# Separate per-engine orders, idle matmuls, and a reordered routed feed-forward in a two-layer attention kernel

**Trace summary.** The page is one execution under the profiler, slowest core; times in us unless marked ns, Lnnn a source line. Parts: engine busy times, 40 slices in busy tenths (PEclk is TensorE's granted clock), DMA queues, the critical chain, the costliest instruction groups (busy, mean ns, idle before and its releaser), DMA issues.

```text
span 159.4 us, 2351 instructions; the slowest of 8 cores (153.3 to 159.4 us)
## 1 busy us (share of the span) xinstructions
PE 130.8 (82%) x813; PEld 95.4 (60%) x813; DVE 88.5 (56%) x290; ACT 71.8 (45%) x145; POOL 59.9 (38%) x84
## 2 busy tenths in 40 slices
PE   0379997668578999969869899999983398999993
PEld 0164543556437876743456688989982275777772
DVE  0396558764787198974896519030325475345452
ACT  3010322644343035544787489977835176322210
POOL 3124404689677025551809103874201134400000
PEclk9999999999955699995978999999999558999999
DMA  6897998000000000000000000000000000000000
GB/s 113 267 291 263 345 304 322 5 4 0 2 1 0 0 0 4 2 2 0 0 0 4 0 0 0 4 0 0 0 4 0 0 0 0 0 6 2 0 0 33
DMA packets 2092, 7.89 MB, mean 49 GB/s; under 512 B 544, under 2 KB 1104, under 8 KB 1696
## 3 DMA queue, kind: packets, MB, share of 16 engines
q1 hardware_dynamic: 1744, 7.64, 14.7%
q10 hardware_dynamic: 336, 0.10, 0.3%
HBM read 7.61 MB, written 0.13 MB: 49 GB/s over the span
## 4 chain that ended last, share of the span: by engine, by line
PE 58%; DVE 24%; issue 5%; POOL 5%; DMA 3%; ACT 3%; SPq 1%; DVEq 0%; POOLq 0%
PE PS L631 8%; PE PS L500 7%; PE PS L739 7%; PE PS L442 4%; PE PS L444 4%; PE PS L443 4%; DVE s_X L1257 4%; DMA s_X<-x 3%; DVE s_nrm L1163 3%; DVE s_stat L1148 3%; PE PS L685 2%; PE PS L733 2%; PE PS L431 2%; PE PS L437 2%; PE PS L686 2%
## 5 line engine op out<-in xcount | busy, mean ns | idle before, releaser
L978 POOL TENSOR_TENSOR s_rstd<-s_ve,s_mhalf 128x2 f32<-128x2 f32 x14 | 10.0, 711 | 30.8 <-DVE s_ve L1158 30.7
L880 ACT ACTIVATE s_pr<-PS,s_shift,s_rnk 128x256 f32<-128x256 f32 x32 | 16.2, 559 | 4.0 <-PE PS L686 4.0
L631 PEld LDWEIGHTS PS<-s_vt,s_pr 128*128 128x128 f32 x128 | 15.8, 191 | 1.0 <-issue 0.2
L631 PE MATMUL PS<-s_vt,s_pr 128*128 128x65 f32 x128 | 16.4, 271 | 0.0
L816 ACT ACTIVATE s_er<-PS,s_slab 128x256 f32<-128x256 f32 x16 | 7.5, 471 | 12.0 <-PE PS L444 12.0
L903 ACT ACTIVATE s_er<-PS 128x256 f32<-128x256 f32 x17 | 6.5, 384 | 14.3 <-PE PS L444 13.4
L587 PE MATMUL PS<-s_slab,s_er 128*128 128x128 f32 x64 | 12.0, 313 | 0.0
L739 PE MATMUL PS<-s_slab,s_pr 128*128 128x128 f32 x68 | 11.8, 299 | 0.0
L993 POOL TENSOR_TENSOR s_nnk<-s_ssk,s_mhalf 128x8 f32<-128x8 f32 x4 | 6.7, 1668 | 12.4 <-DVE s_ssk L1285 12.3
L442 PE MATMUL PS<-s_xh,s_gbuf 128*128 128x256 f16 x34 | 10.5, 308 | 0.0
L443 PE MATMUL PS<-s_xl,s_gbuf 128*128 128x256 f16 x34 | 10.5, 308 | 0.0
(11 more groups left out here) (234 smaller groups left out, 317.9 us busy)
## 6 DMA issues: line engine op xcount, KB each, us to landing
s_gbuf<-slab SPq DMA_DIRECT2D x1, 2176.0 KB, 18.4
s_slab<-slab SPq DMA_DIRECT2D x1, 1360.0 KB, 21.5
s_slab<-slab SPq DMA_DIRECT2D x1, 1024.0 KB, 12.5
s_slab<-slab SPq DMA_DIRECT2D x1, 768.0 KB, 8.9
s_RW<-rows SPq DMA_DIRECT2D x1, 532.0 KB, 6.4
s_slab<-slab SPq DMA_DIRECT2D x1, 516.0 KB, 10.1
s_slab<-slab SPq DMA_DIRECT2D x1, 404.0 KB, 5.0
s_X<-x SPq DMA_DIRECT2D x2, 128.0 KB, 4.1
```

Of the source, the lines that this page charges most:

```text
L631: last = mm(PV[g][t][:, h % HG * DV:(h % HG + 1) * DV], both(pr[:, n % SLOTS, :], j)[:, tile(t)], vt[:, 2 * kp + j, h, :], start=False, st ...
L880: last = nc.scalar.activation(both(pr[:, k % SLOTS, :], j), both(SIM[SIM_BANK[k]], j), ACT.Exp, bias=shift[:, :], scale=rnk[:, hf, t, hd:h ...
L978: g.tensor_tensor(rstd[:, s, :], ve[:, s, :], mhalf[:, 0:NT], ALU.pow).then_inc(rstd_ready[s], 1)
```

**Timings so far.**

| | before |
|---|---|
| time, median of 2 runs | 160.29 us (159.54 to 161.05) |
| time of the profiled execution | 161.19 us |
| its span, slowest of 8 cores (core 2) | 159.4 us |
| spans of the 8 cores | 153.3 to 159.4 us |
| TensorE matmul (PE) busy | 130.8 us, 82% |
| TensorE weight loads (PEld) busy | 95.4 us, 60% |
| VectorE (DVE) / ScalarE (ACT) / GpSimd (POOL) busy | 88.5 / 71.8 / 59.9 us |

**Reference program.**

```python
x = x + _L0_xattn_ref(_layernorm(x), ctx, ...)   # fold, norm, 8-head attention onto 32 context rows, norm,
                                                 # relu(x @ lin1.T + b) @ lin2.T, norm
x = x + _L0_ffn_ref(_layernorm(x), ...)          # 8 experts, top 2, all computed, weighted by combine
x = x + _L1_xattn_ref(ctx, _layernorm(x), mask, ...)   # 8 heads of 64 over 32 context + 512 rows, norm
x = x + _L1_ffn_ref(x, ...)
```

```python
scores = jax.nn.sigmoid(xf @ gate_weight.T)              # 32 experts
sfc = scores + e_score_correction_bias                   # 8 groups of 4: best 4 groups, then top 6 experts
tw = take(scores, topk_idx); tw = tw / (tw.sum(-1) + 1e-20) * 2.5
def expert_step(acc, (gu, dn, c)):                       # each expert 64 wide
    return acc + c[:, None] * (silu(xf @ gu[:I].T) * (xf @ gu[I:].T) @ dn.T)
out = sum over experts + (silu(xf @ shared_gate.T) * (xf @ shared_up.T)) @ shared_down.T
_layernorm: (x - mean) / sqrt(var + 1e-5)
```

**Change tried.** The one list becomes four, one for each engine. TensorE's has a new step, "idle", of 24, 4, 4 and 24 products of a zeroed tile. The norms' constant is a third triple of statistics (mean 0, variance sum 128 times the constant) that the aggregation takes in, so the adding instruction goes; the second norm of a doubled norm is folded into a constant. The contracted sides of 16 and 64 rows (expert bias, routing weights, bias rows) are padded with zeros to 128. In the last block the shared expert becomes plane 0 and its down product is added on its own; the weights go into the gated plane in place, unnormalised and scaled, and the row's 1/sum is applied at the end; the down products of planes 1 to 14 have the down weights stationary and the 256 rows moving, into a transposed sum that is turned back, and only planes 15 and 16 keep the former form; the routing loses its copies of the top values. The first row of constants and the transposed context get early transfers of their own, and the output leaves in two transfers. The core of the diff:

```diff
-    other.v_rows late.attn/6 set.split/9 other.k_turn/0 other.k_turn/1 late.attn/7 late.attn/8 late.attn/9
+TURNED_PLANES = 14
...
+PE_ORDER = """
+    set.idle/24/6 own.x_turn set.fold_w set.fold_bias own.fold set.context_kv set.idle/4/3 other.x_turn
+    set.query_keys other.fold own.n1_turn own.scores set.value_out other.n1_turn
+    set.ctx_turn other.scores set.idle/4/0 own.probs_turn own.ca other.probs_turn other.ca set.ctx_rows1 own.n2_turn own.lin1
+    set.ctx_turn1 own.lin2 other.n2_turn other.lin1 own.y_turn own.gate0 own.hidden/0 own.hidden/1 other.lin2 own.out/0
+    own.hidden/2 own.out/1 own.hidden/3 own.out/2 own.hidden/4 own.out/3 own.hidden/5 own.out/4 other.y_turn
...
+    late.attn/12 late.attn/13 late.attn/14 late.attn/15 late.attn/16 late.attn/17 late.wo_first late.attn/18
+    late.wo set.idle/24/5 late.z_turn late.route late.gate_up/0 late.gate_up/1 late.gate_up/2 late.shared late.gate_up/3
+    late.gate_up/4 late.gate_up/5 late.gate_up/6
+    late.comb1_turn late.gate_up/7 late.weights/1 late.weights/2 late.down/1 late.weights/3
+    late.down/2 late.gate_up/8 late.weights/4 late.down/3 late.weights/5 late.down/4 late.gate_up/9 late.weights/6
+    late.down/5 late.weights/7 late.gate_up/10 late.down/6 late.weights/8 late.gate_up/11 late.down/7
+    late.weights/9 late.gate_up/12 late.down/8 late.weights/10 late.gate_up/13 late.down/9 late.weights/11
+    late.gate_up/14 late.down/10 late.weights/12 late.gate_up/15 late.down/11 late.weights/13 late.gate_up/16 late.down/12
+    late.weights/14 late.down/13 late.weights/15 late.down/14 late.weights/16 late.down/15 late.turn_back late.down/16
+"""
...
-        stat = sb("stat", [P, 3, NT, 6])
+        stat, stat2 = sb("stat", [P, 3, NT, 9]), sb("stat2", [P, 2, NT, 9])
         mv = sb("mv", [P, 3, NT, 2])
-        ve, rstd = sb("ve", [P, 3, NT]), sb("rstd", [P, 3, NT])
+        rstd = sb("rstd", [P, 3, NT])
         xh, xl = sb("xh", [P, 3, SH], F16), sb("xl", [P, 3, SH], F16)
...
-            if p == EP:
+            if p == 0:
                 return piece16(len(PIECES) - 1, part)[:, which * P:(which + 1) * P]
-            per = PIECE // P
-            return piece16(FIRST_G + 2 * (p // per) + which, part)[:, p % per * P:(p % per + 1) * P]
+            per, e = PIECE // P, p - 1
+            return piece16(FIRST_G + 2 * (e // per) + which, part)[:, e % per * P:(e % per + 1) * P]
...
-        b2p, b2_low = sb("b2p", [PARTS * E0, P], F16), sb("b2_low", [PARTS * E0, P], F16)
-        sel0 = sb("sel0", [PARTS * E0, E0 * P], F16)
-        sel1 = sb("sel1", [PARTS * E1, EP * P], F16)
+        b2p, b2_low = sb("b2p", [P, P], F16), sb("b2_low", [PARTS * E0, P], F16)
+        sel0 = sb("sel0", [P, E0 * P], F16)
+        sel1 = sb("sel1", [P, EP * P], F16)
...
-        fu = slab[IN_E][:, 0:FU_SLOTS * SH].rearrange("p (k t) -> p k t", t=SH)
+        slots = [slab[IN_E][:, k * SH:(k + 1) * SH] for k in range(8)]
+        slots += [hT[:, k // FC, k % FC, :] for k in range(2 * FC)] + [kf[:, 0, 0:SH]]
...
-                if name == "fold_w":
+            def set_up(name, count=0, at=0):
+                if name == "idle":
+
+                    for _ in range(count):
+                        mm(PS[:, at, 0:SH], still[:, 0:P], still[:, :], start=True, stop=True)
+                elif name == "fold_w":
...
+                elif name == "weights":
+                    if k == 1:
+                        pe.wait_ge(combT_ready, 1)
+                    if k >= 3:
+                        pe.wait_ge(act_ready, k - 2)
+                    mm(one(WEIGHT_PS[k % 2]), sel1[:, tile(k - 1)], comb1T[:, :], start=True, stop=True)\
+                        .then_inc(w1_psum, 1)
+                elif name == "shared":
+                    pe.wait_ge(*gated_plane(0))
+                    for t in range(NT):
+                        last = mm(SHARED_PS[:, tile(t)], slots[0][:, tile(t)], W("sh_downT"), start=True, stop=True)
+                    last.then_inc(prod_psum[LATE], 1)
                 elif name == "down":
 
-                    if k < EP:
-                        if k == 0:
-                            pe.wait_ge(combT_ready, 1)
-                        if k >= 2:
-                            pe.wait_ge(act_ready, k - 1)
-                        mm(one(WEIGHT_PS[k % 2]), sel1[:, tile(k)], comb1T[:, :], start=True, stop=True)\
-                            .then_inc(w1_psum, 1)
-                    p = k - 1
-                    if p >= 0:
-                        pe.wait_ge(act_ready, p + 1)
+                    pe.wait_ge(act_ready, k)
+                    if k <= TURNED_PLANES:
+                        last = mm(FFN_T, W("downT", k - 1), slots[k], start=(k == 1), stop=(k == TURNED_PLANES))
+                        if k == TURNED_PLANES:
+                            last.then_inc(ffn_psum, 1)
+                    else:
                         for t in range(NT):
-                            last = mm(FFN_PS[:, tile(t)], fa[:, p % 3, tile(t)],
-                                      W("downT", p) if p < EP else W("sh_downT"),
-                                      start=(p + t == 0), stop=(p == PLANES - 1 and t == NT - 1))
-                        last.then_inc(ffn_psum, 1)
-
-            for stream, step in ORDER:
+                            last = mm(FFN_PS[t], slots[k][:, tile(t)], W("downT", k - 1),
+                                      start=(k == TURNED_PLANES + 1), stop=(k == EP))
+                            if k == EP:
+                                last.then_inc(ffn_psum, 1)
+                elif name == "turn_back":
+                    pe.wait_ge(ffnT_copied, 1)
+                    for t in range(NT):
+                        mm(FFN_PS[t], ffnT[:, tile(t)], ident, start=False, stop=False)
...
+                elif name == "score_low":
+                    pool.wait_ge(sig_ready, 1)
+                    then(g.tensor_scalar(scor_up[:, :, :], scor[:, :, :], CS, 1.0, ALU.mult, ALU.mult))
+                    pool.wait_ge(high_done, len(HIGH_ORDER) + 1)
+                    g.tensor_tensor(scorp[:, 1, :, :], scor_up[:, :, :], scorp[:, 0, :, :], ALU.subtract)\
+                        .then_inc(score_parts, 1)
...
-                    dve.wait_ge(ctx_in_sb, 32)
-                    then(v.bn_stats(cstat[:, :], ctx_rows[:, :]))
-                    then(v.bn_aggr(cmv[:, :], cstat[:, :]))
-                    v.tensor_scalar(cve[:, :], cmv[:, 1:2], EPS, None, ALU.add).then_inc(ctx_stats, 1)
+                    dve.wait_ge(ctx_in_sb, 16)
+                    then(v.bn_stats(cstat[:, 0:6], ctx_rows[:, :]))
...
             def stats(s, src, twice=False):
 
 
+                of = stat2 if twice else stat
                 for t in range(NT):
-                    last = v.bn_stats(stat[:, s, t, :], src[:, tile(t)])
+                    last = v.bn_stats(of[:, s, t, 0:6], src[:, tile(t)])
                 then(last)
-                spread(s, twice)
-
-            def spread(s, twice=False):
+                spread(s, of)
+
+            def spread(s, of):
 
                 for t in range(NT):
-                    last = v.bn_aggr(mv[:, s, t, :], stat[:, s, t, :])
-                then(last)
-                gain, add = (1.0 + EPS, EPS * EPS) if twice else (1.0, EPS)
-                v.tensor_scalar(ve[:, s, :], mv[:, s, :, 1], gain, add, ALU.mult, ALU.add).then_inc(stats_ready[s], 1)
+                    last = v.bn_aggr(mv[:, s, t, :], of[:, s, t, :])
+                last.then_inc(stats_ready[s], 1)
...
-            def pick(k, values, n, mx, top, hit):
+            def pick(k, values, n, mx, hit):
 
                 for t in range(NT):
-                    last = v.max(mx[:, t, :], values[:, t, 0:n])
+                    last = v.max(mx[:, t, :], values[:, t, 0:n + 8 - k])
                 then(last)
-                then(v.tensor_copy(top[:, :, 0:k], mx[:, :, 0:k]))
                 for t in range(NT):
-                    last = v.match_replace(hit[:, t, 0:n + 8 - k], top[:, t, :], values[:, t, 0:n + 8 - k], PICK)
+                    last = v.match_replace(hit[:, t, 0:n + 8 - k], mx[:, t, :], values[:, t, 0:n + 8 - k], PICK)
                 then(last)
...
-                    pick(TG, grp, NG, mx1, topg, hitg)
+                    pick(TG, grp, NG, mx1, hitg)
                 elif step == ("pick", 1):
-                    then(v.tensor_scalar(hitg[:, :, 0:NG], hitg[:, :, 0:NG], PICK, None, ALU.is_ge))
-                    then(v.tensor_tensor(cand[:, :, 0:E1].rearrange("p t (g s) -> p t g s", s=GS), s4,
-                                         hitg[:, :, 0:NG].unsqueeze(3).broadcast_to([P, NT, NG, GS]), ALU.mult))
-                    pick(K1, cand, E1, mx1, top1, hit1)
+                    for t in range(NT):
+                        last = v.scalar_tensor_tensor(
+                            cand[:, t, 0:E1].rearrange("p (g s) -> p g s", s=GS),
```

(105 more changed lines are left out.)

211 lines of the change are left out of this document (117 added, 94 removed).

**Forecast.** TensorE was taken as the limit in the last block, behind a norm chain where it idles at half clock. Terms 2.8 + 2.0 + 1.8 + 0.6 + 1.5 = 8.7 us, so 160.3 - 8.7 = 151.6 us, range 147 to 157.

**Effect.** Slower: a run takes 2.6% more time than it did.

The changed kernel takes 165.67 us in the median of 11 runs (164.13 to 170.56), the kernel before on the same chips 160.83 us (159.54 to 161.90). The ratio is 1.0256, with a 95% interval of 1.0185 to 1.0326: slower by about 2.6%. The profiled execution took 164.88 us; its span is 163.0 us on the slowest core, core 3, and 159.5 to 163.0 us over the cores.

The account below looks back on a forecast made before the run.

Parts of the forecast that it names:

- The early part: own-first order, small transfers, clock, 1.5 us of gain: Early part of the kernel: own-first order, earlier small transfers and the clock gain 1.5 us, a guess without a row.
- The down product, 0.2 us a plane, 2.8 us: Last block: two weight loads instead of four for 14 planes, half the saved load time counted, 2.8 us in all.
- Padding is free: Products padded with zeros to 128 rows: taken to cost nothing, with no term in the sum.
- The idle products before the last norm's turn, 2.0 us: Ahead of the last block: idle products hold full clock, so the 4 us from 128 to 132 shrink to 2.
- The norms, 0.2 us each: Between a norm's aggregation and power: dropping the adding instruction saves 0.2 us for about nine norms on the chain, 1.8 us.
- The routing weights, 0.6 us: Last block: the shorter routing takes off TensorE's wait of 0.6 us for the routing weights.
- The way to the other side: Attention or last block: idle and padded products bring half clock, half the gain is lost, 172 us; slower given 0.03.

**Why the prediction was wrong.**

Predicted were 151.6 us and "faster" at 0.88; the time is 165.7 us, slower by 2.6%. **The main cause is the new order of the early part.** With the orders of the four engines put back to the common one for the head alone (up to the first experts), and all else of the change in place, the kernel took 150.3 us. By the ratios to the kernel before on the same chips (1.0256 and 0.9283) the own-first order costs 15.7 us, and the rest of the change gains 11.5 us. About half of the cost is TensorE standing, and half is the same products running at half clock: up to the first expert product TensorE stood 21.3 us against 13.7 and was busy for 37.3 us against 29.8 with the same 173 products, and its granted clock was at 0.50 for 23.3 us against 1.7.

*The early part: own-first order, small transfers, clock, 1.5 us of gain.* This is the step that failed, and it was the one without a row. The orders were not compared engine by engine. VectorE's order serves the own half first, but TensorE's does not: it has the other half's turn of the probabilities and its product ahead of the own half's next turn. So each waits for the other. VectorE stood 2.50 us in front of the own half's statistics while the other half's exponentials lay ready, and TensorE then waited 2.5 us for just those probabilities; putting the other half's softmax first, after the context products were back in place, gave 4.2 us. The context's products, moved behind the other half's attention, started at 37.0 us instead of 21.2, and GpSimd, which needs 4.7 us for them (40.35 to 45.09 us) and then splits weights, held up the turn of the context's keys by 3.5 us and a norm's power by 1.9 us; putting them back gave 3.1 us. The other 8.4 us came back with the rest of the head's order. The larger part of them goes with the clock: with those two moves undone, 21.5 us of the head were still at 0.50, and the same products were busy for 6.0 us longer and TensorE stood for 3.5 us longer than with the whole order put back. One row of the standing is TensorE's wait of 3.0 us at 9.9 us for the other half's first norm, whose statistics VectorE took at 10.6 us, though its input needs no result of the own half. Which of the remaining moves costs what, and which of them keeps the clock low, stays open.

*The down product, 0.2 us a plane, 2.8 us.* The mechanism was right and the size too high: from the down product's start to the next start it was 0.548 us before and 0.434 after, at full clock, which is 0.11 us a plane and 1.6 us for 14.

*Padding is free.* Wrong, and in the kernel's favour. The product that spreads the routing weights, with 64 rows, began 0.21 us after the one ahead of it and the next one 0.21 us after it; with 128 rows both steps are 0.11 us. For the routing weights of 16 planes that is 16 x 0.20 = 3.2 us of TensorE's time. The expert biases with 16 rows show the same steps, 0.21 and 0.21 before, 0.11 and 0.11 after, but the stretch they lie in (63.2 us before, 63.0 to 63.9 in the kernels after) did not get shorter. No run changed the padding alone, so what it is worth in the whole time is not shown.

Together a plane went from 1.51 to 1.20 us at full clock, and the stretch from the last norm's turn to the end from 31.2 us to 26.4 in the fastest core of the changed kernel; 1.6 + 3.2 = 4.8 us is as much. That the last block came out near the 5.4 us forecast for it (2.8 + 2.0 + 0.6) is luck: its largest part is the term put at nothing. In six of eight cores of the profiled execution a plane took 1.45 us, because the granted clock was 0.81 there, and the stretch 29.2 us.

*The idle products before the last norm's turn, 2.0 us.* They held the clock at 1.00 between 124 and 132 us on the profiled core, as forecast. But six of the other seven cores of that execution stood at 0.50 around 134 us all the same. Without these products the stretch from the turn to the end took 27.2 us, with them and without the 0.81 between 26.3 and 27.6 in five variants, and the whole time was 164.8 us. The step was over-sized. Its row was also that of the slowest core, at half clock from 122.8 to 133.0 us; on five of the other seven the clock was back at 1.00 by 127 us (on one of them it fell again at 129.5).

*The norms, 0.2 us each.* Right for one norm: from the end of the aggregation to the start of the power it is 0.07 us, before it was 0.27. That nine of them lie on the chain is not shown.

*The routing weights, 0.6 us.* Moot. TensorE no longer waits for them, but its order puts their turn behind seven planes and the shared product instead of four planes, so it comes 8.5 us after the last norm's turn, before 8.1.

*The way to the other side.* It named a lower clock elsewhere, brought by the idle and padded products, in the attention or the last block. Half clock did come, but in the head, and the new order brought it: with the same idle and padded products in the common order only 1.7 us of the head were at 0.50. In the last block the clock was 0.81, which cost the six cores up to 2.8 us (29.2 against 26.4). That is not what made the kernel slower: this execution took 164.9 us, no more than the median, and the variant without the early idle products, whose clock was 1.00 at the end, took 166.8 us.

**What to carry to other kernels.**

When one common order becomes one order for each engine, lay the orders side by side before counting any gain: for each step that an engine takes early, look whether the engine that feeds it, or that it feeds, takes it early too. An engine in strict order that stands in front of one stream's step blocks the other stream's ready work, and two engines that disagree on who is first both stand. Setup work off the path belongs early, where its slow engine has time; moved late it turns up between two steps of the path. Standing can cost twice: in the order that made TensorE stand for 7.6 us more its clock was also at half for 21.6 us more. Look at the starts of the products and not only at their lengths when a shape changes: the narrow product itself took 0.28 us before and 0.27 after, and the 0.20 us lay in the steps around it. And a term of a sum without a row should widen the range, above all when the largest part of the diff is in it.

**What the runs showed of the hardware.**

**The granted clock reads 1.00 before the first change on record, whatever the products take.** In the kernel before, on core 2, the same product of 128x256 took 1.19 us at 18.3 us and 0.70 us at 25.3 us; the clock column says 1.00 for both. TensorE's timeline:

```profile
18.30 1.19 PE L523 MATMUL PS<-s_QK,s_feat 128*128 128x256 f32 x2
...
25.34 0.70 PE L523 MATMUL PS<-s_QK,s_feat 128*128 128x256 f32 x2 [0.66 <-ACT s_feat L758]
```

After the change, at a recorded 0.50, it took 1.22 us at 17.9 us. So TensorE ran at half speed at 18 us of the kernel before, too, and the row of clocks (1.00 there from 17 to 19 us, 0.50 after the change) makes the changed kernel look the slower on account of a clock that was the same for this product. In the first microseconds a product's own length is the measure.

**A product with few rows takes a step of 0.21 us on each side, a full one 0.11.** Between an f16 product with 256 columns and an f32 product, at full clock, the product with 16 rows (expert biases, before) starts 0.205 us after the one ahead, and the next one 0.208 us after it; with 128 rows (after) both are 0.109, in the medians of 96 such places each. With 64 rows (routing weights) it is 0.205 and 0.210. Filling the rows with zeros costs no time here and saves 0.20 us a product.

**A clock of 0.81, neither 1.2 nor 2.4 GHz,** held from about 140 us (139.5 to 140.7) to the end on six of eight cores. It doesn't come with the last block alone: six variants of the changed kernel, all with the same products from the last norm's turn on, showed 1.00 there in their profiled executions. What brings it stays open.

**One execution's cores are not the kernel's.** In the profiled executions the median core ended its last product 7.0 us later after the change (159.8 against 152.8 us). Over 13 other executions before and 6 after the change the middle core's span grew by 4.7 us (157.3 to 162.0) and the slowest core's by 3.7 (159.3 to 163.0).
